# A new order of the first work of a fused cross-attention and mixture-of-experts block: x first, weights prepared by columns, second pair of heads moved up, first values moved back

### What is the reference?

```python
def _L0_xattn_ref(queries, keys, values, wq_w, wq_b, wk_w, wk_b, wv_w, wv_b, mk, mv, wo_w, wo_b):
    q = (queries @ wq_w + wq_b).reshape(B, S, H, DK).transpose(0, 2, 1, 3)
    k_proj = keys @ wk_w + wk_b
    v_proj = values @ wv_w + wv_b
    k_ext = jnp.concatenate([k_proj, jnp.broadcast_to(mk, (B, MEM, H * DK))], axis=1)
    v_ext = jnp.concatenate([v_proj, jnp.broadcast_to(mv, (B, MEM, H * DV))], axis=1)
    ...
    scores = jnp.einsum('bhsd,bhtd->bhst', q, k) / jnp.sqrt(jnp.float32(DK))
    attn = jax.nn.softmax(scores, axis=-1)
    out = jnp.einsum('bhst,bhtd->bhsd', attn, v)
    out = out.transpose(0, 2, 1, 3).reshape(B, S, H * DV)
    return out @ wo_w + wo_b

x = x + jnp.tanh(g_xattn[0]) * _L0_xattn_ref(_layernorm(x), ctx_1024, ctx_1024, ...)
x = x + jnp.tanh(g_ffn[0]) * _L0_ffn_ref(_layernorm(x), ...)
```

### What was edited?

The load of the first block of x is issued ahead of the identity. The wq, wk and wv weights are split in two column ranges, the first 256 columns (two pairs) and the rest, as separate tasks: seven on ScalarE in place of four, three on VectorE in place of one, four on GpSimd in place of three. GpSimd's first one now waits for VectorE's first low part of wk, which stands behind the normalisation of x on VectorE. On TensorE the first x goes ahead of the first context and the small vectors, the second half of the memory keys (w, 1) moves into the first period and the first values (V, 0) and (V, 1) move from among the first maxima into it, (V, 2) moves to the second period, and the projections of the second pair move to between the first maxima. The matmuls on zeros are 26, 2, 2 and 6 in new places instead of 20, 6 and 13. ScalarE runs one small exponential ahead of its first copy.

```diff
@@ -53,7 +53,10 @@
 RECIPS = 8
 RING = 4
-HELD = (20, 6, 13)
+HELD = (26, 2, 2, 6)
+EARLY = 2 * P
 ROUTE_OPS = 15
 ROUTE_STEPS = 6
 SPLITS = 5
@@ -64,26 +67,26 @@
-PE_TURN = {"h": [(8 * NBLK, -4.65), (8 * NBLK, -4.55), (8 * NBLK, -4.45)], "c": [(8, -4.14)], "w": [(8 * NBLK, -4.035), (8 * NBLK, -4.03)], "b": [(8 * NBLK, -2.02)], "x": [(8, -2.14)],
+PE_TURN = {"h": [(8 * NBLK, -4.65), (8 * NBLK, -0.69), (8 * NBLK, -0.44), (8 * NBLK, -0.3)], "c": [(8, -4.14)], "w": [(8 * NBLK, -4.035), (8 * NBLK, 0.66)], "b": [(8 * NBLK, -2.02)], "x": [(8, -2.14)],
            "Q": [(1, -1.26)], "K": [(1, -1.08)], "V": [(1, -1.32)],
...
 ACT_TURN = {"t": [(8 * NBLK, -9)], "c": [(8, -4.06)],
-            "u": [(8 * NBLK, -3.98), (8 * NBLK, -3.96), (8 * NBLK, -2.1), (8 * NBLK, -0.9)],
-            "w": [(8 * NBLK, -3.975), (8 * NBLK, -3.97)], "b": [(8 * NBLK, -1.95)], "x": [(8, -2.06)],
+            "u": [(8 * NBLK, -3.98 + 0.01 * k) for k in range(7)],
+            "w": [(8 * NBLK, -3.975), (8 * NBLK, 0.74)], "b": [(8 * NBLK, -1.95)], "x": [(8, -2.06)],
             "Q": [(1, -1.18)], "K": [(1, -1.0)], "N": [(1, -0.22)], "E": [(1, 0.09), (1, 0.19), (1, 0.68)], "T": [(1, 1.48)],
             "H": [(4, 6.6), (4, 6.95), (4, 7.6), (4, 7.95)], "Y": [(8, 8.93)], "L": [(8, 17.93)], "X": [(8, 19.1)]}
-DVE_TURN = {"s": [(8, -3.5)], "c": [(8, -3.98)], "w": [(8 * NBLK, -3.94), (8 * NBLK, -3.93)],
-            "u": [(8 * NBLK, -3.9)], "x": [(8, -1.98)], "Q": [(1, -1.14)], "K": [(1, -0.93)], "V": [(1, -1.24)],
+DVE_TURN = {"s": [(8, -3.5)], "c": [(8, -3.98)], "w": [(8 * NBLK, -3.94), (8 * NBLK, 0.77)],
+            "u": [(8 * NBLK, -3.9 + 0.01 * k) for k in range(3)], "x": [(8, -1.98)], "Q": [(1, -1.14)], "K": [(1, -0.93)], "V": [(1, -1.24)],
             "M": [(1, -0.8), (1, -0.7), (1, -0.44), (1, -0.34)],
...
             "L": [(8, 18.04)], "H": [(8, 18.97), (8, 19.42), (8, 19.5), (8, 19.95), (8, 20.42), (8, 20.5)]}
-POOL_TURN = {"r": [(8, -3.0)], "n": [(8, -2.9)], "u": [(8 * NBLK, -1.9), (8 * NBLK, -1.85), (8 * NBLK, -0.85)],
+POOL_TURN = {"r": [(8, -3.0)], "n": [(8, -2.9)], "u": [(8 * NBLK, -1.9 + 0.01 * k) for k in range(4)],
              "W": [(1, -1.45)], "D": [(1, 0.57), (1, 0.8)], "C": [(4, 6.36), (4, 6.46), (4, 7.3), (4, 7.43)],
              "B": [(4, 7.06), (4, 7.19), (4, 8.06), (4, 8.19)], "R": [(8, 16.1)], "U": [(8, 16.2), (8, 16.2), (8, 16.2), (8, 16.2)]}
-UNITS = {"h": len(HELD), "w": 2, "b": 1, "t": 1, "u": 4, "c": NBLK, "x": NBLK, "s": NBLK, "n": NBLK, "r": NBLK, "Q": PAIRS, "K": PAIRS, "V": PAIRS, "M": CH * PAIRS,
+UNITS = {"h": len(HELD), "w": 2, "b": 1, "t": 1, "u": 7, "c": NBLK, "x": NBLK, "s": NBLK, "n": NBLK, "r": NBLK, "Q": PAIRS, "K": PAIRS, "V": PAIRS, "M": CH * PAIRS,
              "N": PAIRS, "S": 3 * PAIRS, "E": 3 * PAIRS, "A": 3 * PAIRS, "P": PAIRS // 2, "O": NGRP, "T": PAIRS, "Z": NBLK, "L": NBLK, "G": NBLK, "H": PAIRS,
@@ -110,13 +113,13 @@
-FIRST_PE = {("b", 0): -4.6, ("c", 0): -4.5, ("x", 0): -4.4, ("w", 0): -4.3, ("w", 1): -4.2, ("Q", 0): -1.2, ("K", 0): -1.1,
-            ("V", 0): -0.6}
-FIRST_ACT = {("u", 0): -4.9, ("u", 1): -4.85, ("b", 0): -4.8, ("c", 0): -4.5, ("x", 0): -4.4, ("w", 0): -4.3, ("w", 1): -4.2,
-             ("u", 2): -3.9, ("u", 3): -0.3, ("t", 0): 0.25}
-FIRST_DVE = {("s", 0): -4.9, ("u", 0): -4.8, ("n", 0): -4.7, ("c", 0): -4.5, ("x", 0): -4.4, ("w", 0): -4.3, ("w", 1): -4.2,
-             ("V", 0): -0.57}
-FIRST_POOL = {("r", 0): -4.8, ("u", 0): -4.7, ("u", 1): -1.4, ("u", 2): -0.4}
+FIRST_PE = {("b", 0): -4.35, ("x", 0): -4.5, ("c", 0): -4.4, ("w", 0): -4.3, ("Q", 0): -1.2, ("K", 0): -1.1,
+            ("Q", 1): -0.79, ("K", 1): -0.78, ("V", 0): 0.665, ("V", 1): 0.68, ("V", 2): 1.665}
+FIRST_ACT = {("u", 0): -4.9, ("u", 1): -4.88, ("u", 2): -4.86, ("u", 3): -4.75, ("x", 0): -4.5, ("c", 0): -4.4,
+             ("b", 0): -4.35, ("w", 0): -4.3, ("u", 4): -0.9, ("u", 5): -0.89, ("Q", 1): -0.7, ("K", 1): -0.6, ("u", 6): -0.05, ("t", 0): 0.25}
+FIRST_DVE = {("s", 0): -4.9, ("n", 0): -4.8, ("u", 0): -4.7, ("u", 1): -4.6, ("x", 0): -4.5, ("c", 0): -4.4, ("w", 0): -4.3,
+             ("u", 2): -0.3, ("Q", 1): -0.25, ("K", 1): -0.2, ("V", 0): 0.74, ("V", 1): 0.75, ("V", 2): 1.74}
+FIRST_POOL = {("r", 0): -4.8, ("u", 0): -4.7, ("u", 1): -1.4, ("u", 2): -1.38, ("u", 3): -0.4}
...
@@ -271,7 +274,7 @@
-        SINGLE = {"c": 0, "x": 1, "V": 0, "Q": 1, "K": 0, "b": 1}
+        SINGLE = {"c": 0, "x": 1, "V": 0, "Q": 1, "K": 0, "b": 1, ("V", 0): 1, ("V", 2): 1}
@@ -287,7 +290,7 @@
...
-                return (4 + SINGLE[kind],)
+                return (4 + SINGLE.get((kind, n), SINGLE[kind]),)
@@ -392,8 +395,8 @@
...
+                load_x(0)
                 sp.dma_start(raw_ident, identity).then_inc(loads["ident_in"], 16)
-                load_x(0)
                 load_ctx(0)
@@ -492,7 +495,9 @@
...
                     if gp == 0:
-                        pe.wait_ge(loads[("wq_lo", "w_lo")[which]], 1)
+                        pe.wait_ge(loads[("wq_lo", "wk_lo")[which]], 1)
+                    if gp == 2:
+                        pe.wait_ge(loads[("wq_lo", "wk_lo")[which]], 2)
                     for n, (ws, xs) in enumerate(((0, 0), (0, 1), (1, 0))):
@@ -502,8 +507,8 @@
...
                     bank = take_single(pe, "V", n)
-                    if n == 0:
-                        pe.wait_ge(loads["w_lo"], 2)
+                    if n in (0, 2):
+                        pe.wait_ge(loads["wv_lo"], 1 if n == 0 else 2)
                     for c2 in range(2):
...
@@ -744,23 +749,23 @@
...
+                act.wait_ge(loads["cleared"], 1)
+                nc.scalar.activation(tg[:, :], minus_half[:, 0:2], ACT.Exp)
                 def context_high(b):
...
                 def weight_high(n):
-                    if n == 0:
-                        act.wait_ge(loads["wq_in"], 16)
-                        nc.scalar.activation(wqk[:, 0, 0, :], raw_w[:, 0, :], ACT.Copy, scale=QSCALE).then_inc(loads["w_hi"], 1)
-                    if n == 1:
-                        act.wait_ge(loads["wk_in"], 16)
-                        nc.scalar.activation(wqk[:, 1, 0, :], raw_w[:, 1, :], ACT.Copy).then_inc(loads["w_hi"], 1)
-                    if n == 2:
-                        act.wait_ge(loads["wv_in"], 16)
-                        nc.scalar.activation(wvs[:, 0, :], raw_w[:, 2, :], ACT.Copy).then_inc(loads["w_hi"], 1)
-                    if n == 3:
+                    if n == 6:
                         act.wait_ge(loads["wo_in"], 16)
                         nc.scalar.activation(wo_sb[:, 0, :, :], raw_wo, ACT.Copy).then_inc(loads["w_hi"], 1)
+                        return
+                    w, cols = (0, 1, 1, 0, 2, 2)[n], slice(0, EARLY) if n in (0, 1, 4) else slice(EARLY, HD)
+                    act.wait_ge(loads[("wq_in", "wk_in", "wv_in")[w]], 16)
+                    to = wvs[:, 0, cols] if w == 2 else wqk[:, w, 0, cols]
+                    nc.scalar.activation(to, raw_w[:, w, cols], ACT.Copy, scale=QSCALE if w == 0 else 1.0).then_inc(loads["w_hi"], 1)
@@ -811,12 +816,11 @@
...
                         after(act, att["summed"], gp - PSLOT)
-                        if gp == 0:
-                            act.wait_ge(loads["wq_lo"], 1)
-                            act.wait_ge(loads["w_lo"], 2)
-                        if gp == 1:
-                            act.wait_ge(loads["w_lo"], 3)
-                            act.wait_ge(loads["mk_tr"], 2)
+                    if gp == 0:
+                        act.wait_ge(loads[("wq_lo", "wk_lo", "wv_lo")[j]], 2)
+                    if gp == 1 and j == 0:
+                        act.wait_ge(loads["wo_lo"], 1)
+                        act.wait_ge(loads["mk_tr"], 2)
                     nc.scalar.activation(probs[:, gp % PSLOT, j, :, :], double_of("S", n)[:, :, :], ACT.Exp).then_inc(att["exped"], 1)
@@ -955,9 +959,15 @@
...
                 def weight_low(n):
-                    dve.wait_ge(loads["w_hi"], 1)
-                    nc.vector.scalar_tensor_tensor(wqk[:, 0, 1, :], raw_w[:, 0, :], QSCALE, wqk[:, 0, 0, :].bitcast(F32),
-                                                   ALU.mult, ALU.subtract).then_inc(loads["wq_lo"], 1)
+                    w, cols = (0, 1, 0)[n], slice(0, EARLY) if n < 2 else slice(EARLY, HD)
+                    dve.wait_ge(loads["w_hi"], (1, 2, 4)[n])
+                    if w == 0:
+                        nc.vector.scalar_tensor_tensor(wqk[:, 0, 1, cols], raw_w[:, 0, cols], QSCALE, wqk[:, 0, 0, cols].bitcast(F32),
+                                                       ALU.mult, ALU.subtract).then_inc(loads["wq_lo"], 1)
+                    else:
+                        nc.vector.tensor_tensor(wqk[:, 1, 1, cols], raw_w[:, 1, cols], wqk[:, 1, 0, cols].bitcast(F32),
+                                                ALU.subtract).then_inc(loads["wk_lo"], 1)
...
@@ -1239,16 +1249,22 @@
...
                 def weight_low(n):
-                    pool.wait_ge(loads["w_hi"], n + 2)
```

(24 more changed lines are left out.)

### What does the profiler show before the change?

One profiled execution on the slowest core, in us unless ns is written; L12 is line 12 of the kernel. 1 busy time (PEld: TensorE's weight loads), 2 busy tenths in 40 slices (PEclk: granted clock), 3 DMA queues, 4 the chain that ended last, 5 costly groups with the idle time before them and its releaser, 6 DMA issues.

```text
span 517.1 us, 9315 instructions
## 1 busy us (share of the span) xinstructions
PE 496.3 (96%) x3486; PEld 356.0 (69%) x3486; DVE 349.1 (68%) x620; ACT 289.1 (56%) x419; POOL 345.8 (67%) x275
## 2 busy tenths in 40 slices
PE   8799999999999999999999999999899699999997
PEld 6566766667666676766667676666578578877785
DVE  3765677556567675758867575876887866669663
ACT  3455654565654565666456566545786544565553
POOL 4453655894598499669749966953778674946663
PEclk9999999999999999999999999999999979999999
DMA  8600001400600330060033007303705000000000
GB/s 293 159 1 1 3 1 25 59 0 1 82 3 2 42 41 1 1 82 2 3 42 41 1 1 126 98 1 42 117 2 71 11 1 21 1 21 1 0 22 20
DMA packets 19516, 18.65 MB, mean 36 GB/s; under 512 B 3224, under 2 KB 14608, under 8 KB 19472
## 3 DMA queue, kind: packets, MB, share of 16 engines
q1 hardware_dynamic: 18272, 15.95, 18.1%
q10 hardware_dynamic: 1200, 2.12, 1.1%
HBM read 8.62 MB, written 1.05 MB: 19 GB/s over the span
## 4 chain that ended last, share of the span: by engine, by line
PE 80%; DVE 8%; issue 4%; ACT 3%; DMA 2%; POOL 2%; SPq 1%; DVEq 0%; POOLq 0%; ACTq 0%
PE double L660 12%; PE bank_o L588 9%; PE double L497 8%; PE double L565 7%; PE bank_o L681 6%; PE double L525 6%; PE bank_o L581 5%; PE double L510 5%; PE double L551 5%; PE double L555 3%; PE bank_o L622 3%; PE bank_s L609 3%; DMA r_bc<-recip 2%; PE bank_s L454 2%; DVE nmax L999 2%
## 5 line engine op out<-in xcount | busy, mean ns | idle before, releaser
L999 DVE TENSOR_REDUCE nmax<-double 128x2 fp32r<-128x768 f32 x128 | 116.6, 954 | 62.0 <-PE double L525 62.0
L820 ACT ACTIVATE probs<-double 128x1024 f32<-128x1024 f32 x96 | 95.9, 1025 | 41.4 <-PE double L565 31.1
L1261 POOL TENSOR_TENSOR psum_keys<-probs 128x1024 f32<-128x1024 f32 x30 | 71.7, 2391 | 39.3 <-ACT probs L820 22.3
L1265 POOL TENSOR_TENSOR psum_keys<-psum_keys,probs 128x1024 f32<-128x1024 f32 x30 | 72.0, 2398 | 23.8 <-ACT probs L820 20.9
L1310 POOL TENSOR_TENSOR qk<-ffn_work,qk 128x512 fp32r<-128x512 f32 x42 | 54.6, 1300 | 30.9 <-ACT qk L887 30.7
L1271 POOL TENSOR_TENSOR o_raw<-o_raw,r_bc 128x512 f32<-128x512 f32 x32 | 42.7, 1345 | 40.3 <-DMA r_bc<-recip 40.3
L588 PE MATMUL bank_o<-probs,v_sb 128*64 128x256 f32 x512 | 60.7, 379 | 0.0
L827 ACT ACTIVATE o_raw<-bank_o 128x512 f32<-128x512 f32 x32 | 19.1, 598 | 73.4 <-PE bank_o L588 73.4
L588 PEld LDWEIGHTS bank_o<-probs,v_sb 128*64 128x64 f32 x512 | 36.8, 137 | 32.1 <-issue 14.3
L565 PEld LDWEIGHTS double<-qk 64*128 64x128 f32 x768 | 54.8, 185 | 4.0
L565 PE MATMUL double<-qk 64*128 64x256 f32 x768 | 56.1, 277 | 0.0
(11 more groups left out here) (180 smaller groups left out, 902.5 us busy)
## 6 DMA issues: line engine op xcount, KB each, us to landing
r_bc<-recip SPq DMA_DIRECT2D x64, 128.0 KB, 3.8
x_tok<-in_x SPq DMA_DIRECT2D x4, 256.0 KB, 6.5
ffn_work<-in_ctx SPq DMA_DIRECT2D x4, 256.0 KB, 8.7
out<-ffn_work SPq DMA_DIRECT2D x3, 256.0 KB, 2.3
ffn_work<-in_L_ffn_w_gate SPq DMA_DIRECT2D x1, 704.0 KB, 5.9
ffn_work<-in_L_ffn_w_up SPq DMA_DIRECT2D x1, 704.0 KB, 6.4
bv_room<-in_L_ffn_w_down SPq DMA_DIRECT2D x8, 88.0 KB, 3.5
probs<-in_L_xattn_wq_w ACTq DMA_DIRECT2D x1, 512.0 KB, 4.0
```

Source lines behind the costliest of these rows:

```text
L820: nc.scalar.activation(probs[:, gp % PSLOT, j, :, :], double_of("S", n)[:, :, :], ACT.Exp).then_inc(att["exped"], 1)
L999: nc.vector.tensor_reduce(nmax[:, gp % 2, c:c + DK + 1:DK], double_of("M", n)[:, :, 0:T], axis=AX.X, op=ALU.max, negate=True).then_inc(att ...
L1261: nc.gpsimd.tensor_tensor(total, at[:, 0], at[:, 1], ALU.add).then_inc(att["summed1"], 1)
L1265: nc.gpsimd.tensor_tensor(total, total, at[:, 2], ALU.add).then_inc(att["summed"], 1)
```

### What were the times without the change?

| | |
|---|---|
| time, median of 3 runs | 520.01 us |
| lowest and highest | 516.18 and 520.06 us |
| the profiled execution: its own time | 519.24 us |
| its span | 517.1 us |
| TensorE busy | 496.3 us (96% of the span) |
| VectorE busy | 349.1 us (68%) |
| GpSimd busy | 345.8 us (67%) |
| ScalarE busy | 289.1 us (56%) |
| mean granted TensorE clock | 0.992 |

### What was expected?

Once the periods run, TensorE was taken to bound the kernel, after an opening of waits. A 3.1 us earlier start less 2.5 us given back made some 0.6 us gained; forecast 519.2 us, range 515.0 to 521.0.

### Did it help?

New time over old: 0.9929, so faster.

| | before | after |
|---|---|---|
| median | 518.08 us (14 runs) | 514.6 us (14 runs) |
| lowest and highest | 516.18 and 521.5 us | 513.54 and 516.54 us |
| ratio | | 0.9929, 95% interval 0.9906 to 0.9952 |
| the profiled execution: time and span | 519.24 and 517.1 us | 514.34 and 512.5 us |
| mean granted TensorE clock in it | 0.992 | 0.997 |

The change makes the kernel 0.7% faster, 3.5 us between the medians (2.5 to 4.9 us by the interval on 518.08 us). The median of before is of 14 runs here; the 520.01 us ahead of the prediction was of three. Part of the gain lies outside the span: time less span was 2.05 to 2.17 us in 43 executions of the kernel before whose span is known, and 1.78 to 1.85 us in the 14 after.

What follows compares the result with a forecast made beforehand.

Steps and rivals of the forecast that it cites:

- early chain: Opening, up to the first projection: normalisation and x load sooner, so the projection at 16.60 us starts about 2.2 us earlier.
- shorter normalisation: Normalisation of x in the opening: 3.19 us beside GpSimd's weight subtraction, about 1 us with that subtraction behind it.
- earlier x: Load of x in the opening: comes "a little sooner", with no size of its own within the 2.2 us.
- stretch of the first maxima: Opening, before the first transposed scores: two value projections and the second pair's projections, 0.94 us each, leave it.
- forecast of 3.1 us at the first transposed scores: End of the waiting part: first transposed scores, before at 25.68 us, start about 3.1 us earlier in all.
- give-back: Full first and second periods: added memory keys, 0.60 us, and two value units, 0.94 us each, cost 2.5 us.
- net gain of the opening: Whole opening: 3.1 us earlier less 2.5 us given back, some 0.6 us gained.
- The clock: Granted TensorE clock, 0.50 at 414 us: the larger unknown, may shift either way, expected to stay as it is.
- starting point: Time of the kernel before: three measurements, 516.18, 520.01 and 520.06 us.
- drop of the clock at the change of stages: Clock of 0.50 at 414 us after a TensorE gap; the three times before may be without and with it.

### Why the prediction missed

The prediction gave 519.2 us with a range of 515.0 to 521.0 and a gain of 0.6 us. Measured were 514.6 us and a gain of 3.5 us (2.5 to 4.9), so both the gain and the range missed. The direction was right. Two terms of its sum were mis-sized: the lead of the first projection, put at 2.2 us, was 3.3 us, because the earlier load of x was given almost nothing and was worth 2.0 us; and the matmul work given back in the full periods, put at 2.5 us, cost 1.75 us.

**The main cause of the gain is the early chain: x loaded first, and the normalisation of x freed of GpSimd's subtraction.** The traces split it: the statistics of x start at 5.51 in place of 7.53 us, and the normalisation takes 1.11 in place of 3.19 us. Of these 4.1 us, 3.3 us reach the first projection. Some 0.7 us are lost because the small vectors and half of the memory keys now stand between the normalised x and that projection on TensorE (from 12.52 to 13.28 us). GpSimd costs little on balance: it casts the identity, which now lands later, and so starts the variance of x 1.0 us behind the statistics and not 0.2 us as before, but the operation itself takes 0.23 in place of 1.02 us.

With this chain alone, 13 matmuls on zeros left out so that they do not hold it up, and everything else as before, the first projection started 2.8 us sooner, that lead was whole at the third pair of heads, and the kernel took 516.03 us against 517.66, ratio 0.9961 (0.9934 to 0.9987). With all the moves on TensorE, but with x again loaded behind the identity and GpSimd's subtraction again beside the normalisation, and the clock kept full in the opening by ten more matmuls on zeros, it took 518.7 us against 516.92, ratio 1.0033 (1.0004 to 1.0062). The moves themselves cost time; the chain pays for them.

Step by step:

- **The early chain, put at 2.2 us, was 3.3 us.** The shorter normalisation was right (about 1 us was forecast, 1.11 measured), and by itself it makes up the 2.2 us. The earlier x, only "a little sooner" in the forecast, was 2.0 us more, although its load was issued just 0.45 us sooner (at 0.72 in place of 1.17 us); no run shows why it gained so much. The Trainium skill, in "SBUF — State Buffer", section "Who interferes with whom", says that VectorE and GpSimd share a port pair as an exclusive lock, which some VectorE operations need. The traces agree for this operation: it took 3.19 us beside a subtraction of 2.40 us, 2.63 us beside one of 1.84 us, and 1.11 and 1.12 us with none beside it.
- **The stretch of the first maxima, put 0.9 us shorter, did not shrink.** From the first scores to the first transposed scores it was 6.58 us before and 6.61 after. The values left it, but the projections of the second pair and ten matmuls on zeros came in, and the last six of these hold up the transpose of the maxima: without the ten it started 0.92 us sooner. Two errors cancelled here, so it was luck that the forecast of 3.1 us at the first transposed scores was met by 3.27.
- **The give-back, put at 2.5 us, was 1.75 us** (the lead went from 3.27 to 1.52 us at the third pair). The terms were taken from the durations of groups, and in a full TensorE a group costs the distance to the next start: the second half of the memory keys has a duration of 0.65 us, but the values behind it start 0.41 us later; one value unit has 0.94 us, two in a row 1.67. The same shows in single matmuls. In the changed kernel those on 512 columns have durations of 0.39 us, and at 402.12, 402.35 and 402.58 us, at full clock, they start 0.23 us apart. The Trainium skill, in "TensorE: Matmul & The Clock Gate", section "Back-to-back issue gap", counts in spacings too: for 512 columns about 131 ns in a sustained stream and about 216 ns for an isolated matmul. The measured 0.23 us is near the second figure and not the first.
- **So the net gain of the opening, put at 0.6 us, was 1.5 us.** This part is fixed: two traces of the kernel before agree on the start of the third pair to 0.05 us.
- **Outside the span the change gained 0.3 us, and the forecast had no term for it.** Time less span was 2.05 to 2.17 us in the kernel before, with or without more matmuls on zeros, 2.24 us with the chain alone, and 1.76 to 1.95 us in every form of the changed kernel. What does this is open.
- **The clock, put as staying as it is, is not settled.** Of 43 executions of the kernel before whose clock is known, 7 had a mean granted clock of 0.990 or less, and their median was 519.71 us; of 14 after the change none was under 0.992. But on one of the two chips of those 43 the mean clock was 0.994, on the other 0.996, and after the change it was 0.996. Between executions of the same clock (0.995 to 0.997) the medians were 517.35 us before (19) and 514.76 us after (10); at 1.000 they were 515.74 (10) and 514.01 us (2). The second traced execution of the kernel before and the traced one after the change, both at 0.997, took 516.57 and 514.34 us. That puts 1.7 to 2.6 us on the work; the remaining 1 to 2 us may be the clock or the spread of the medians. That matmuls on zeros among the first maxima can hold the clock is shown in the changed kernel: without the ten of them the mean clock was 0.992, and in that trace the clock is at 0.50 from 21.4 to 24.8 us. That the kernel before loses its clock there is not shown: in both of its traces the clock is full from 4 to 60 us. With more matmuls on zeros in the same stretch it had a mean clock of 0.997, but a ratio of 0.998 (0.9954 to 1.0007), which settles nothing.
- **The starting point was too high by 1.9 us.** The forecast started from 520.01 us, the median of three runs; the median of 14 was 518.08. (With 0.6 us off it would be 519.4; the 519.2 has 0.2 us more off without a reason.) The forecast read the three times as with and without the drop of the clock at the change of stages. That drop was there in both traces of the kernel before, for 6.8 us in the one at 519.24 us and for 3.4 us in the one at 516.57, so it is rather its length that differs; the clocks of those three runs are not known.

What stays open: the lead of the first profiled pair grows from 1.6 to 2.2 us between 195 and 365 us in steps of 0.2 us, and by 2.4 us more from there to the end. The last part is of the single execution: in a second trace of the kernel before the gap at the change of stages is 2.2 us, as after the change, where its first had 3.4, and against it the lead is 1.95 us at 364 us and 1.9 us at the end. Steps of 0.2 us also stand between the two traces of the kernel before; what makes them was not found. No trace was taken of a slow-clocked execution of the chain alone, so where its lower clock arises is open too.

### What carries over to other kernels?

When work moves from a stretch of waits into a full TensorE, price it by the distance between starts, not by the duration of its rows, and price the filling that goes in its place as well. Give an earlier load a term of its own: here it was worth as much as the shorter normalisation. Run the parts of a composite change alone: here the chain gained, the moves cost, and only the sum was seen in the time. Matmuls on zeros delay what stands behind them, here by 0.9 us, where the low clock without them cost 1.5 us in the trace, so count both.

### What was not expected of the hardware?

- Behind a gap of 2.43 us ahead of the first transpose the granted clock fell to 0.50 (1.2 GHz) at 14.6 us and stayed there for 10 us. With the gap filled it stayed at 1.00. With the gap the median was 5.2 us above that of the kernel before on the same chip (522.81 and 517.66 us), with the gap filled 1.8 us (518.7 and 516.92 us, on another chip).
- The clock also fell behind shorter gaps. Without the ten matmuls on zeros TensorE was busy for 0.72 us from 18 to 20 us and for 0.91 us from 20 to 22 us, and the clock was at 0.50 from 21.4 us. With them it was busy for 2.00 and 1.68 us there, and the clock stayed at 1.00. In the kernel before it was busy for 0.85 us from 18 to 20 us, then for 1.67 us, and the clock stayed at 1.00 too.
- GpSimd's addition to the variance of four columns took 1.02 us beside VectorE's weight subtraction and 0.23 us without it.
